# A graph kernel on one core: two VectorE passes over the matrix visit its tiles in another order, with row sums and L tiles rescheduled

### What is the reference?

```python
def _laplacian(A):
    d = jnp.sum(A, axis=-1)
    dinv = 1.0 / jnp.sqrt(d)
    return A * dinv[:, None] * dinv[None, :]

def _poly(A, theta):            # theta has two entries
    t = jax.nn.sigmoid(theta)
    P = jnp.eye(N)
    seg = P
    for i in range(2):
        seg = seg @ A
        P = P + seg * t[i]
    return P

S = _laplacian(adj)             # adj is 1354 x 1354, f32
S = _poly(S, theta)
S = _laplacian(S)
rank = jnp.argsort(jnp.argsort(-S, axis=-1), axis=-1)
S = S * jnp.where(rank < 4, 1.0, 0.0)          # the four largest of each row
h = jnp.maximum(_layernorm(x), 0.0)            # x is 1354 x 64
out = x + (S @ h) @ W.T + b
```

### What does the change do?

The y pass begins with the four tiles that the head left in their slots (10, 7, 8, 9), and the z pass with the four that the y pass visited last (6, 5, 4, 3), so each pass loads 7 tiles; V is a slot as well, and a visit writes its product over its own tile, or into a scrap tile where the tile is kept. The store and broadcast of each vector are issued ahead of the loads of its pass. ScalarE's row sum writes the high part of A, which VectorE cast before. L(2) is scaled and rounded in column blocks, between the first two visits; L(3) and L(4) are finished in and after the y pass; L(5) is transposed before the z pass, gets its diagonal in it, and its rounding and low part come after it. L(6) is transposed after the z pass and finished after rank(1).

```diff
-    PIECES = [range(0, 1), range(1, 4)] + BLK[1:]
+    SUMMED = {1: (), 2: (3,), 3: (4,), 4: (5, 6), 5: (7, 8), 6: (9, 10), 7: (11,)}
...
-        streamed = list(range(HEAD, NB)) + list(range(NT)) * 2
...
+        slots = [prod[:, i, :] for i in (4, 3, 5, 0, 1)] + [V[:, :]]
         MV1 = NB - HEAD
-        MV2 = MV1 + NT
-
-        slots = stream + [prod[:, i, :] for i in range(2)]
-        slot_of = [n % len(slots) if n < MV1 else (n - MV1) % RING for n in range(len(streamed))]
-
-        slot_of[MV2 + 6:] = [(2, 0)[n % 2] for n in range(NT - 6)]
-
-        def occupant_before(n):
-
-            return max((i for i in range(n) if slot_of[i] == slot_of[n]), default=None)
+        loads = [(k, n % (RING + 2)) for n, k in enumerate(range(HEAD, NB))]
+        loads += [(0, 0), (1, 1), (2, 2), (3, 5), (4, 0), (5, 1), (6, 2)]
+        MV2 = len(loads)
+        loads += [(0, 2), (1, 1), (2, 0), (7, 5), (8, 2), (9, 0), (10, 5)]
+        streamed = [k for k, _ in loads]
+        slot_of = [slot for _, slot in loads]
+
+
+        y_visits = [8, 5, 6, 7] + list(range(MV1, MV2))
+        z_visits = [MV2 - 1, MV2 - 2, MV2 - 3, MV2 - 4] + list(range(MV2, len(loads)))
+        visits = y_visits + z_visits
+        KEPT = set(z_visits[0:4])
+        LAST_IN_3 = max(i for i, n in enumerate(visits) if slot_of[n] == 1) + 1
...
             def load_stream(n):
-                old = occupant_before(n)
-                if old is not None and old < MV1:
+                old = max((i for i in range(n) if slot_of[i] == slot_of[n]), default=None)
+                if old is not None and old in visits:
+                    sp.wait_ge(mv_done, last_visit(old))
+                elif old is not None:
                     sp.wait_ge(lo_ready, lo_count(streamed[old]))
-                elif old is not None:
-                    sp.wait_ge(mv_done, old - MV1 + 1)
+                elif n >= MV1:
+                    sp.wait_ge(Llo_ready, NC)
...
             sp.wait_ge(T_made, T_count(1))
             load_stage(2, stage_in[0])
-            load_stream(MV1)
+            store_vector(0)
+            broadcast_vector(0)
             load_stage(3, stage_in[1])
-            store_vector(0)
-            load_stream(MV1 + 1)
-            broadcast_vector(0)
-            for n in range(MV1 + 2, MV2 + 1):
+            for n in range(MV1, MV2):
                 load_stream(n)
-                if n == MV1 + 5:
+                if n == MV1 + 3:
                     sp.wait_ge(T_made, T_count(2))
                     load_stage(4, stage_in[0])
-                if n == MV1 + 8:
-                    sp.wait_ge(T_made, T_count(3))
-                    load_stage(5, stage_in[1])
+            sp.wait_ge(T_made, T_count(3))
+            load_stage(5, stage_in[1])
             store_vector(1)
-            load_stream(MV2 + 1)
             broadcast_vector(1)
-            for n in range(MV2 + 2, len(streamed)):
+            for n in range(MV2, len(loads)):
                 load_stream(n)
-                if n == MV2 + 6:
+                if n == MV2 + 3:
                     sp.wait_ge(T_made, T_count(4))
                     load_stage(6, stage_in[0])
+            store_vector(2)
+            broadcast_vector(2)
             sp.wait_ge(T_made, T_count(5))
             load_stage(LATE, late_stage_in)
...
-                if k:
-                    act.wait_ge(deg_ready, k)
-                nc.scalar.activation(act_junk[0:lanes(k), :], src, ACT.Copy,
+                high = A_hi[:, k, :] if k <= MIX else A_lo[0:lanes(k), MIX, :]
+                if k == MIX:
+                    act.wait_ge(masks_ready, 4)
+                nc.scalar.activation(high, src, ACT.Copy, scale=sign_of_A[:, :] if k == MIX else 1.0,
                                      accum_out=deg[0:lanes(k), k:k + 1]).then_inc(deg_ready, 1)
...
+            def high_L2(c):
+                cols = slice(BLK[c][0] * P, min(BLK[c][-1] + 1, MIX) * P)
+                nc.scalar.activation(L_hi[:, 0, cols], LT2[:, cols], ACT.Copy).then_inc(Lhi_ready, 1)
...
+            act.wait_ge(ln_sqrt_in, 1)
+            nc.scalar.activation(rstd[:, :], mean[:, :], ACT.Sqrt).then_inc(ln_sqrt, 1)
+            act.wait_ge(LT_turned, 1)
+            scale_main(LT2, BLK[0]).then_inc(LT2_scaled, 1)
+            scale_main(LT2, BLK[1]).then_inc(LT2_scaled, 1)
+            act.wait_ge(LT_ready, 1)
+            high_L2(0)
+            scale_main(LT2, range(BLK[2][0], MIX)).then_inc(LT2_scaled, 1)
+            copy_product(0, 0, 0)
+            act.wait_ge(LT2_scaled, 2)
+            high_L2(1)
             act.wait_ge(T_made, T_count(2))
             scale_mixed(0).then_inc(LT_scaled, 1)
-            act.wait_ge(LT_ready, 1)
...
-            scale_tile(5, 1)
-
-            high_tile(5, 1)
-            act.wait_ge(slot_freed, 1)
+            scale_turned(5)
+            act.wait_ge(mv_done, LAST_IN_3)
             copy_product(3, 1, 3)
-            scale_tile(6, 0)
+            scale_transposed(5, 1)
             act.wait_ge(rs_in, 1)
             nc.scalar.activation(w[:, :], deg2[:, :], ACT.Sqrt).then_inc(rs_sqrt, 1)
+            high_tile(5, 1)
+            scale_turned(6)
+            copy_product(4, 0, 4)
+            scale_transposed(6, 0)
             high_tile(6, 0)
-            copy_product(4, 0, 4)
...
-            def times_vector(n, dst, k0, k1):
+            def times_vector(n, dst, i0, i1):
 
                 dve.wait_ge(vec_in, 16 * (n + 1))
-                for k in range(k0, k1):
-                    i = (MV1, MV2)[n] + k
-                    wait_streamed(dve, i)
-                    if NT * n + k:
-                        dve.wait_ge(mv_done, NT * n + k)
-                    if i - 1 == last_in_middle:
-                        dve.sem_inc(slot_freed, 1)
-                    v.tensor_tensor_reduce(out=V[0:rows(k), 0:N], in0=slots[slot_of[i]][0:rows(k), :],
-                                           in1=vec_bc[0:rows(k), 0:N], scale=1.0, scalar=0.0,
+                for i in range(n * NT + i0, n * NT + i1):
+                    load = visits[i]
+                    k = streamed[load]
+                    tile = slots[slot_of[load]][0:rows(k), :]
+                    wait_streamed(dve, load)
+                    if i:
+                        dve.wait_ge(mv_done, i)
+                    v.tensor_tensor_reduce(out=scrap[0:rows(k), 0:N] if n == 0 and load in KEPT else tile,
+                                           in0=tile, in1=vec_bc[0:rows(k), 0:N], scale=1.0, scalar=0.0,
                                            op0=ALU.mult, op1=ALU.add,
                                            accum_out=dst[0:rows(k), k:k + 1]).then_inc(mv_done, 1)
 
 
-            dve.wait_ge(LT2_scaled, 2)
+            times_vector(0, yv, 0, 1)
+            dve.wait_ge(LT2_scaled, 1)
             v.tensor_tensor(LT2[:, 2 * P:3 * P], LT2[:, 2 * P:3 * P], t0_ident[:, :], ALU.add).then_inc(LT_ready, 1)
-            low_L2(0)
-            low_L2(1)
-
-            dve.wait_ge(ln_centered, 1)
-            v.reduce_sum(mean[:, :], h[:, :, :], AX.X).then_inc(ln_var, 1)
-            dve.wait_ge(ln_var, 1)
-            v.tensor_scalar(mean[:, :], mean[:, :], 1.0 / F, EPS, ALU.mult, ALU.add).then_inc(ln_sqrt_in, 1)
-            low_L2(2)
+            times_vector(0, yv, 1, 2)
+            for c in range(NC):
+                low_L2(c)
             dve.wait_ge(Llo_ready, NC)
             turn_tile(3, 1, LT)
-            dve.wait_ge(ln_sqrt, 1)
-            rsqrt_newton(rstd[:, :], mean[:, :], ln_newton, 0)
-            dve.sem_inc(ln_rstd, 1)
-            times_vector(0, yv, 0, 5)
+            times_vector(0, yv, 2, 6)
             add_diagonal(3)
-            times_vector(0, yv, 5, 6)
+            times_vector(0, yv, 6, 9)
             low_L(3, 1)
             turn_next(4, 0)
-            times_vector(0, yv, 6, NT)
+            times_vector(0, yv, 9, NT)
             dve.wait_ge(mv_done, NT)
             v.tensor_tensor(tmp[:, :], s[:, 0:NT], yv[:, :], ALU.mult).then_inc(rs_step, 1)
             dve.wait_ge(rs_step, 6)
-            turn_vector(1, tmp[:, :])
+            publish_vector(1, tmp[:, :])
             add_diagonal(4)
             low_L(4, 0)
             turn_next(5, 1)
-            times_vector(1, zv, 0, 6)
+            times_vector(1, zv, 0, 5)
             add_diagonal(5)
-            times_vector(1, zv, 6, 7)
-            low_L(5, 1)
-            turn_next(6, 0)
-            times_vector(1, zv, 7, NT)
+            times_vector(1, zv, 5, NT)
             dve.wait_ge(mv_done, 2 * NT)
+            dve.sem_inc(slot_freed, 1)
 
...
-            turn_vector(2, c_col[:, :])
-            add_diagonal(6)
-            low_L(6, 0)
-            turn_next(7, 1)
+            publish_vector(2, c_col[:, :])
+            low_L(5, 1)
+            turn_next(6, 0)
             dve.wait_ge(rs_step, 15)
             dve.wait_ge(vec_in, 48)
 
...
             rank(0)
+            rank(1)
+            next_L(6)
+            rank(2)
+            rank(3)
```

(176 more changed lines are left out.)

40 lines of the change are left out of this document (13 added, 27 removed).

### Where does the old version spend its time?

One profiled execution on the slowest core, in us unless ns is written; L12 is line 12 of the kernel. 1 busy time (PEld: TensorE's weight loads), 2 busy tenths in 40 slices (PEclk: granted clock), 3 DMA queues, 4 the chain that ended last, 5 costly groups with the idle time before them and its releaser, 6 DMA issues. The chain is left out here.

```text
span 272.7 us, 3287 instructions
## 1 busy us (share of the span) xinstructions
PE 236.7 (87%) x1170; PEld 197.6 (72%) x1170; DVE 193.8 (71%) x311; ACT 90.1 (33%) x189; POOL 71.1 (26%) x73
## 2 busy tenths in 40 slices
PE   6779999998999999990699999999999999999100
PEld 6667888776798897890588988888888889768000
DVE  0788878979758274365956447997997997999541
ACT  1678745764234035003224512602702602100000
POOL 2130000092023200000000004266166166266552
PEclk9999999999999999999599999999999999999955
DMA  5947638860999976699481264120000000000010
GB/s 172 423 176 223 180 83 243 163 197 23 301 265 302 221 44 33 263 288 282 141 237 29 13 191 108 25 62 14 10 14 14 10 16 19 7 19 19 19 52 11
DMA packets 14826, 33.49 MB, mean 123 GB/s; under 512 B 4829, under 2 KB 9244, under 8 KB 14814
## 3 DMA queue, kind: packets, MB, share of 16 engines
q1 hardware_dynamic: 13022, 31.59, 42.8%
q0 software_dynamic: 1648, 1.74, 2.8%
q10 hardware_dynamic: 144, 0.00, 0.0%
HBM read 32.61 MB, written 0.71 MB: 122 GB/s over the span
## 5 line engine op out<-in xcount | busy, mean ns | idle before, releaser
L945 PE MATMUL U<-A_hi,L_lo 128*128 128x512 f32 (+3 forms) x321 | 120.3, 375 | 9.8 <-DVE L_hi L722 8.9
L946 PE MATMUL U<-A_lo,L_hi 128*128 128x512 f32 (+3 forms) x321 | 118.4, 369 | 0.0
L947 PE MATMUL U<-A_hi,L_hi 128*128 128x512 f32 (+3 forms) x321 | 118.4, 369 | 0.0
L945 PEld LDWEIGHTS U<-A_hi,L_lo 128*128 128x128 f32 (+1 forms) x321 | 59.6, 186 | 21.3 <-DVE L_hi L722 8.9
L947 PEld LDWEIGHTS U<-A_hi,L_hi 128*128 128x128 f32 (+1 forms) x321 | 59.3, 185 | 10.6
L946 PEld LDWEIGHTS U<-A_lo,L_hi 128*128 128x128 f32 (+1 forms) x321 | 59.6, 186 | 10.1
L760 DVE CUSTOM_DVE_ANT_0 V<-prod,vec_bc 128x1354 f32<-128x1354 f32 (+1 forms) x22 | 35.8, 1628 | 28.0 <-DMA prod<-in_adj_dram 18.7
L405 POOL DMA_INDIRECT gathered<-g_scratch,index x24 | 29.8, 1241 | 93.1 <-DVE index L848 82.5
L451 ACT ACTIVATE LT<-LT,s 128x128 f32<-128x128 f32 x80 | 24.3, 390 | 34.2 <-DVE LT L666 34.2
L510 ACT ACTIVATE L_hi<-LT 128x1536 fp32r<-128x1536 f32 x8 | 11.9, 1488 | 67.5 <-DVE LT L709 57.8
L405 POOL DMA_INDIRECT h<-g_scratch,index x20 | 22.6, 1132 | 32.5 <-DVE index L848 27.9
(11 more groups left out here) (133 smaller groups left out, 179.9 us busy)
## 6 DMA issues: line engine op xcount, KB each, us to landing
prod<-in_adj_dram SPq DMA_DIRECT2D x28, 677.0 KB, 7.3
row_stage<-in_adj_dram SPq DMA_DIRECT2D x32, 160.0 KB, 6.1
vec_bc<-vec_scratch SPq DMA_DIRECT2D x3, 677.0 KB, 5.6
row_stage<-in_adj_dram SPq DMA_DIRECT2D x2, 677.0 KB, 6.4
prod<-in_adj_dram SPq DMA_DIRECT2D x4, 338.5 KB
gathered<-g_scratch,index POOLq DMA_INDIRECT x24, 2.4
y_out<-in_x_dram SPq DMA_DIRECT2D x1, 320.0 KB
g_scratch<-h POOLq DMA_DIRECT2D x1, 320.0 KB, 5.2
```

Of the source, the lines that this page charges most:

```text
L945: mm.matmul(o, lo, A_hi[:, k, c0:c1], start=(k == 0), stop=False)
L946: mm.matmul(o, hi, A_lo[:, k, c0:c1], start=False, stop=False)
L947: return mm.matmul(o, hi, A_hi[:, k, c0:c1], start=False, stop=False)
```

### How long did it take before?

| | us |
|---|---|
| median of 3 runs | 272.23 |
| profiled execution, its own time | 274.44 |
| span of the profiled execution | 272.7 |
| PE busy | 236.7 (87%) |
| DVE busy | 193.8 (71%) |
| ACT busy | 90.1 (33%) |
| L760, the visits of the two passes, x22 | 35.8 busy, mean 1.628 each, 28.0 idle before them, 18.7 of it for a tile's load |
| load of one tile (677 KB), issue to landing | 7.3 |
| load of vec_bc (677 KB), issue to landing | 5.6 |
| DMA from 119.0 to 122.0 us | share 0.87, 271 GB/s |
| last visit of the y pass ends / last of the z pass | 98.26 / 144.04 |
| third chunk of the last product is scaled by VectorE (L882) | 258.31 |

### What was expected?

Two chains compete, TensorE's products and VectorE's work behind the z pass; L(6) at 159.3 us, five products plus lateness to 262, and a 14.4 us tail give 276 us; less half a microsecond, 275 predicted, range 265 to 281.

### Faster or slower?

Slower: a run takes 0.82% more time than it did.

The changed kernel takes 274.28 us (median of 20 runs, 271.95 to 277.0), the kernel before 271.92 us in the same comparison (20 runs, 269.26 to 274.78): ratio 1.0082, 95% interval 1.0052 to 1.0113. Its profiled execution took 273.32 us with a span of 271.1 us, so this one profile looks 1.6 us shorter than the one of before, although the runs say the opposite.

What follows compares the result with a forecast made beforehand.

Steps and rivals of the forecast that it cites:

- Slower by a few microseconds, 275 us: Whole kernel: 275 us predicted, 3 to 4 us more than before by the sum; chance of slower 0.56.
- its own sum: Whole kernel: z pass's end near 128 us plus about 148 us, giving 276 us.
- both passes ending earlier but still paced by loads: y and z passes: seven tile loads of 2.5 us each; z's end near 128 us, before 144.0.
- the timetable of the y pass: y pass: estimated from 56 to 92 us, where it ended at 98.3 before.
- L(6) is ready 31.3 us after the z pass's end: VectorE behind the z pass: vector's turn 16.2 us, two ranks of 5.6, L(6)'s own 3.9; ready at 159.3.
- TensorE waits about 5 us for L(6): TensorE after L(5)'s product, expected to end near 153 to 155 us: waits about 5 us until L(6) at 159.3.
- Five products and 1.5 us of lateness between ranks: TensorE from L(6) on: five products at 20.2 us plus about 1.5 us of lateness, ending at 262 us.
- The tail of 14.4 us from the last chunk's scaling: Kernel's end: 14.4 us, counted from the last product's end, taken from 258.31 to 272.7 before.
- The break-even, with the z pass ending near 124.5 us: z pass's end: the change neither gains nor loses time if it comes near 124.5 us.

### Why was the prediction right, and which of its terms were off?

**The main cause.** L(6), the operand that TensorE needs for its seventh product, was moved on VectorE behind the third vector's turn (stored to HBM and broadcast back) and two ranks, and this costs more time than the earlier end of the z pass, the second of the two passes over the matrix, saves. In the two profiles of the kernel before, the span is the z pass's end plus 128.6 us (144.1 to 272.7, 140.6 to 269.2); in the changed one it is the end plus 147.8 us (123.3 to 271.1), 19.2 us more. Putting that move into the kernel before made it the end plus 148.0 us, 293.59 us in all against 271.87. Taking it out of the changed kernel, with L(7) two ranks earlier and the later tiles a rank or two earlier, gave 265.61 us, ratio 0.9764 (0.9686 to 0.9842), where the change as made has 1.0082 (1.0052 to 1.0113).

**Why taking it out gives back 8.7 us and not 19.2.** Two chains run to the end, and the later one counts. In the kernel before it was VectorE's ranks, with the gathers of their rows: TensorE had ended its last product at 253.1 us, and VectorE came to it 5.2 us later. In the changed kernel it is TensorE, and with L(6) early it still is: TensorE runs six products without a stop from L(5), ready at 126.7 us, to 248.6, and the stretch behind the z pass (122.3 to 262.6) is 140.3 us. So 20 us of earlier pass can't become 20 us of time. In the kernel before TensorE began on L(5) at 132.0 and 128.5 us in the two profiles, only 5.2 and 1.7 us later, since the change put L(5)'s low part behind the pass.

**Slower by a few microseconds, 275 us: right, in part by luck.** Measured were 274.28 us against 271.92. The sum, with the medians: 271.92 less the 1.7 us that lie outside the span in the profiled executions of before (274.44 and 272.7) is a span of 270.2 and so a z pass that ends near 141.6 us; 274.28 less 2.2 us (273.32 and 271.1) is 272.1 and 124.3 us. The pass ends 17.3 us earlier, the stretch behind it is 19.2 us longer, and 0.5 us more lies outside the span: +2.4 us, as the medians say. This is an estimate from two profiles of before and one of the changed kernel, not a profile of the median executions. The luck is in the number and in part in the sign: the forecast was a span of 276 us less half a microsecond, where the span profiled is 271.1 us and the launch takes 2.2 us more than its span. With the pass's end at 123.3 instead of 128, its own sum would have given about 271 us, less than the 272.23 us it was compared with.

**What the change wins, both passes ending earlier but still paced by loads: right in direction, too small in size.** The z pass's end was put near 128 us and came at 123.3. The step that failed is the timetable of the y pass: its first visit was put at 56 us and its last end at 92, and it ran from 52.5 to 86.0. Its vector was published at 39.0 us (45.4 before) and was there 13.5 us later. The second vector took 12.9 us to come (86.0 to 98.9), not 14 to 15. The z pass itself took 24.4 us where 22 were expected (30.8 before).

**L(6) is ready 31.3 us after the z pass's end: right.** Measured 31.2 us (123.3 to 154.5): 16.2 for the vector's turn, two ranks of 5.6, and 3.9 for diagonal, high and low part. This term made the forecast slower rather than faster, and it came whole from rows of the kernel before, because the change put known pieces of work in another order.

**TensorE waits about 5 us for L(6): right, 6.1 us.** Its product of L(5) ended at 148.5 us, not 153 to 155, as L(5) was ready at 127.7 us and not near 133.

**Five products and 1.5 us of lateness between ranks: the total right, one term wrong.** From L(6)'s readiness to the last chunk's scaling it took 102.4 us, against 102.5 predicted. But TensorE waited nowhere between those products. What stood in the place of the lateness was its clock: granted 0.50 from 154.7 to 160 us, after the wait. It was left out of the sum; about half of those 5 us is lost work.

**The tail of 14.4 us from the last chunk's scaling: 14.2.** That the sum could join it to the last product's end is due to TensorE setting the end in the changed kernel; in the kernel before, the scaling came 5.2 us behind that product.

**The break-even, with the z pass ending near 124.5 us: off.** The pass's end at which the change would cost nothing was set against the one profile at hand, whose execution was 2.5 us above the kernel's median. Against the median span of about 270.2 us it is 270.2 - 147.8 = 122.4 us. With the pass's end at 123.3, as profiled, the first figure would have said faster by a microsecond, and the runs say slower. The error of 4.7 us in the pass's end and this one of 2.1 us worked against each other, and the forecast of slower stood partly by that.

**What was not the cause.** TensorE's remaining wait of 3.5 us for L(5), whose low part the change had put behind the z pass: with that work back in the pass the wait vanished, the pass took 26.9 us instead of 24.4, TensorE waited 16.1 us for L(6), and the kernel took 277.08 us. That holds while L(6) comes late; with L(6) early the six products count from L(5), and no run moved L(5) there. Nor TensorE's wait of 3.1 us at 56.8 us, put down to ScalarE's copy of a product: it is still 2.8 us in the runs at 269.78 and 265.61 us. Nor the total work of VectorE, which fell from 193.8 to 185.4 us busy: the run at 265.61 us does the same work as the changed kernel. With only L(6) ahead of the ranks, and tile 7 still turned behind two of them, it was 269.78 us; TensorE then stood 2.7 us for the last columns of tile 7, so the tile behind L(6) has to move up as well.

**Reading the page.** TensorE is the busiest engine on both pages (87% and 88%), and its work is unchanged. The Trainium skill, Perfetto Trace Analysis, section Identifying the Most-Contended Engine, says to find the engine with the highest occupancy, to judge TensorE's headroom by MFU (the share of its peak arithmetic that is used) or by the busy share of its weight loads, and to optimize that engine first. The traces agree for the changed kernel, whose weight loads are busy 74% of the span and whose last chunk waits for TensorE. They don't for the end of the kernel before: weight loads 72%, VectorE 71%, and it was VectorE that came last, by 5.2 us. And what fed TensorE too late in the changed kernel was VectorE, 68% busy, by the order of its program.

### What carries over to other kernels?

When a change reorders an in-order engine's program, find for each piece of work who needs it next and when, and add up what now stands ahead of it: the gain ahead of a shared point (here the z pass's end) and the distance from that point to the end are two separate terms, and both can be read from the profile before. Then ask which other chain takes over once the first is shortened, here TensorE's six products from L(5). Work that the busiest engine needs next belongs into the wait that is there anyway (here the 9 us in which VectorE stood for the third vector), not behind the work that this wait releases. And compare one profile with the spread of the runs before a microsecond of it decides a sign.

### What did the runs show of the hardware that was not expected?

The two executions of the same kernel before differ by 3.5 us of span (272.7 and 269.2), and all of it is there when the z pass ends (144.1 and 140.6); 3.0 us of it when the y pass ends (98.3 and 95.2). The waits for tile loads in the passes were 18.7 us in the first and 14.9 us in the second. Why the loads came at another pace is not shown.

The third vector's turn costs 16.2 us from the pass's end in both kernels, and most of it is not the broadcast. The DMA queue's timeline of the changed kernel (start, time of issue, operation):

```profile
125.80 0.33 SPq L288 DMA_DIRECT2D vec_scratch<-vec_cols  x1
126.16 0.43 SPq L290 DMA_DIRECT2D vec_scratch<-vec_cols  x1
133.66 0.32 SPq L296 DMA_DIRECT2D vec_bc<-vec_scratch  x1
```

VectorE's own work on the vector is the first 2.5 us. The store of 5.5 KB follows: one part of 5.0 KB in pieces of 40 bytes and one of 0.5 KB in pieces of 4 bytes. It takes 7.9 us until the broadcast can be issued; the broadcast of 677 KB is then there 5.9 us later (139.5). The Trainium skill, DMA: Bandwidth & Descriptors, section Specifications, gives 512 bytes as the least transfer for full rate, with a read-modify-write below it. Both parts lie below that, and yet the profile has the first landing 1.4 us after its issue and the second, a tenth of the bytes, after 6.9 us (medians of three). No run here changed the size of the pieces or left one part out, so what the 7.9 us are due to is not shown.
